# Bias of the attention values: from the evacuation of V to a bias operand on the attention's result

### Which function is being tuned?

```python
# x: 4 x 512 x 256, 16 heads of 16; ctx: 4 x 512 x 128
h = layernorm(x)
v  = heads(h @ Wv + bv);     y  = softmax(causal(q k^T * scale)) @ v
vc = heads(ctx @ Wcv + bcv); y += softmax(qc kc^T * scale) @ vc
x = x + tanh(g_xattn) * (y @ Wp + bp)
x = x + tanh(g_ffn) * moe(layernorm(x))     # 1 shared and 8 routed experts, 2 a token
```

### What was edited?

ScalarE copies the values out of PSUM as they are, in its own order of work. A new load on ScalarE's queue brings the two value biases with the columns over the partitions, in elements of 4 bytes; VectorE adds the two once after the projections, and ScalarE's copy of YT takes the sum as a bias operand.

```diff
--- before.py
+++ after.py
@@ -96,6 +96,8 @@
         row_sb = sb("row_sb", [P, 3 * DM + 2])
         rowb = row_sb[:, 0:3 * DM].rearrange("p (t c) -> p t c", t=3)
         gates_g = row_sb[:, 3 * DM:3 * DM + 2]
+        value_biases = sb("value_biases", [P, 2, KT])
+        value_bias = sb("value_bias", [P, KT])
         tanh_g = sb("tanh_g", [P, 2])
         warm = sb("warm", [P, 1])
         ffn_c = sb("ffn_c", [P, 1])
@@ -245,6 +247,7 @@
         shared_w_in, expert_w_in = sem("shared_w_in"), sem("expert_w_in")
         tanh_ready, tbp_ready, ffn_c_ready = sem("tanh_ready"), sem("tbp_ready"), sem("ffn_c_ready")
         table_warm = sem("table_warm")
+        value_biases_in, value_bias_ready = sem("value_biases_in"), sem("value_bias_ready")
         stats_done, aggr_done, rstd_step, xn_ready = sem("stats_done"), sem("aggr_done"), sem("rstd_step"), sem("xn_ready")
         tr_done, trT_ready, mm_done = sem("tr_done"), sem("trT_ready"), sem("mm_done")
         split_high, split_rest, split_low = sem("split_high"), sem("split_rest"), sem("split_low")
@@ -481,6 +484,9 @@
             act.dma_start(wproj[:, 2], w_proj[:, 2]).then_inc(proj_in[2], 16)
             act.dma_start(wcross, w_cross).then_inc(proj_in[4], 16)
             act.dma_start(wp_sb[:], w_out).then_inc(late_in, 16)
+            act.dma_start(value_biases[:], row_params[0:2 * DM].rearrange("(t k p) -> p t k", t=2, k=KT),
+                          allow_slow_non_contiguous=True).then_inc(
+                value_biases_in, 16)
             act.dma_start(wg_sb[:], Wg.rearrange("(k p) n -> p k n", p=P)).then_inc(late_in, 16)
             for s, n in ((exp_done, EXP0), (o_copied, OC0), (xT_ready, XT0), (hT_ready, HT0)):
                 act.sem_inc(s, n)
@@ -510,6 +516,9 @@
                     if last and i == 3:
                         high_rows(0, 0, 0)
                     if kind == "value":
+                        act.wait_ge(mm_done, len(OUTPUTS) * b + i + 1)
+                        act.copy(V[:, b, 1 - t, 2 * half:2 * half + 2, :].rearrange("p t c -> p (t c)"),
+                                 ps[:, MM_BANK + (len(OUTPUTS) * b + i) % MM_RING]).then_inc(value_ready, 1)
                         continue
                     s = NSPLIT * b + n
                     r = s % SPLIT_RING
@@ -568,8 +577,12 @@
 
                 act.wait_ge(misc_ready, MR0 + job(b, "prev", name) + 1)
                 k = int(name[-1])
-                to = YT if name[:2] == "yt" else xTs[b - 1]
-                act.copy(to[:, k], ps[:, 0 if b == BATCH and k else MISC_BANK]).then_inc(misc_free, 1)
+                bank = ps[:, 0 if b == BATCH and k else MISC_BANK]
+                if name[:2] == "yt":
+                    act.wait_ge(value_bias_ready, 1)
+                    act.activation(YT[:, k], bank, ACT.Identity, bias=value_bias[:, k:k + 1]).then_inc(misc_free, 1)
+                else:
+                    act.copy(xTs[b - 1][:, k], bank).then_inc(misc_free, 1)
 
             def router_exp(b):
                 act.wait_ge(misc_ready, MR0 + job(b, "prev", "logits") + 1)
@@ -679,7 +692,7 @@
                                       ALU.subtract, ALU.mult).then_inc(xn_ready, 1)
 
             def projections_batch(b, last):
-                n = m = 0
+                n = 0
                 for i, (kind, t, half) in enumerate(OUTPUTS):
                     if i == 2 and not last:
                         first_stats(b + 1)
@@ -691,13 +704,7 @@
                         unit_max(b - 2, b - 2, k)
                     bank = ps[:, MM_BANK + (len(OUTPUTS) * b + i) % MM_RING]
                     if kind == "value":
-                        dve.wait_ge(mm_done, len(OUTPUTS) * b + i + 1)
-                        if b == 0 and m == 0:
-                            dve.wait_ge(row_params_in, 16)
-                        dve.tensor_tensor(V[:, b, 1 - t, 2 * half:2 * half + 2, :],
-                                          bank.rearrange("p (t c) -> p t c", t=2),
-                                          rowb[:, t:t + 1].to_broadcast([P, 2, DM]), ALU.add).then_inc(value_ready, 1)
-                        m += 1
+                        continue
                     else:
                         s = NSPLIT * b + n
                         dve.wait_ge(split_high, s + 1)
@@ -802,6 +809,8 @@
             dve.wait_ge(bias_in, 16)
             for b in range(BATCH):
                 projections_batch(b, b == BATCH - 1)
+            dve.wait_ge(value_biases_in, 16)
+            dve.tensor_tensor(value_bias[:], value_biases[:, 0], value_biases[:, 1], ALU.add).then_inc(value_bias_ready, 1)
             dve.wait_ge(tanh_ready, 1)
             dve.tensor_scalar(tbp[:], rowb[:, 2], tanh_g[:, 0:1], None, ALU.mult).then_inc(tbp_ready, 1)
```

### What does the profiler show before the change?

One profiled execution on the slowest core, in us unless ns is written; L12 is line 12 of the kernel. 1 busy time (PEld: TensorE's weight loads), 2 busy tenths in 40 slices (PEclk: granted clock), 3 DMA queues, 4 the chain that ended last, 5 costly groups with the idle time before them and its releaser, 6 DMA issues.

```text
span 822.4 us, 12282 instructions
## 1 busy us (share of the span) xinstructions
PE 773.2 (94%) x4012; PEld 395.1 (48%) x4013; DVE 436.8 (53%) x653; ACT 394.0 (48%) x815; POOL 236.4 (29%) x277
## 2 busy tenths in 40 slices
PE   3998989999999999999999989998999999999993
PEld 1554533333443435343343446555656566656562
DVE  1669897777788676777866126632222222222220
ACT  1443257767767776777767951110232333333331
POOL 2785441211122121221113120473032323232322
PEclk9999999999999999999999999999899999999997
DMA  8486663433432234343220044584123232323221
GB/s 235 150 233 189 161 193 92 98 98 98 105 85 63 68 82 105 99 99 85 65 55 2 9 140 168 167 281 165 35 45 45 45 45 45 45 45 46 44 45 19
DMA packets 58031, 80.06 MB, mean 97 GB/s; under 512 B 8192, under 2 KB 44800, under 8 KB 57984
## 3 DMA queue, kind: packets, MB, share of 16 engines
q1 hardware_dynamic: 49408, 68.13, 29.9%
q0 software_dynamic: 7152, 9.34, 7.0%
q10 hardware_dynamic: 1424, 1.98, 1.0%
HBM read 49.86 MB, written 29.56 MB: 97 GB/s over the span
## 4 chain that ended last, share of the span: by engine, by line
PE 80%; DVE 7%; ACT 5%; issue 4%; DMA 2%; POOL 1%; SPq 0%; DVEq 0%; ACTq 0%; POOLq 0%
PE ps L1357 16%; PE ps L1221 12%; PE ps L1207 12%; PE ps L1371 8%; PE ps L1192 7%; PE ps L1380 7%; DVE maxes L726 4%; PE ps L1167 4%; ACT arena L550 3%; PE ps L1389 3%; PE ps L1364 2%; PE ps L1259 2%; PE ps L1235 1%; PE ps L1346 1%; PE ps L1195 1%
## 5 line engine op out<-in xcount | busy, mean ns | idle before, releaser
L550 ACT ACTIVATE arena<-ps 128x512 f32<-128x512 f32 (+3 forms) x512 | 252.1, 520 | 97.3 <-PE ps L1207 90.6
L726 DVE TENSOR_REDUCE maxes<-ps 128x2 f32<-128x1024 f32 (+3 forms) x256 | 255.1, 1022 | 73.6 <-PE ps L1195 59.2
L1207 PE MATMUL ps<-arena 98*128 98x512 bf16 (+3 forms) x512 | 168.8, 344 | 10.1 <-ACT arena L550 3.8
L1357 PE MATMUL ps<-arena 128*128 x312 | 147.5, 596 | 0.0
L1192 PE MATMUL ps<-arena 96*128 96x512 bf16 (+3 forms) x512 | 139.3, 340 | 3.9 <-DVE maxes L726 3.2
L1207 PEld LDWEIGHTS ps<-arena 98*128 98x128 bf16 x512 | 48.3, 97 | 153.8 <-ACT arena L550 129.5
L1221 PE MATMUL ps<-arena 128*32 128x512 f32 (+3 forms) x1024 | 115.9, 524 | 2.6 <-issue 1.2
L1101 POOL DMA_INDIRECT out<-arena x39 | 60.6, 1553 | 190.3 <-ACT arena L642 187.2
L887 DVE SCALAR_TENSOR_TENSOR arena<-arena,ps 128x512 f32<-128x512 f32 x39 | 26.8, 688 | 139.1 <-ACT arena L631 139.1
L1047 POOL TENSOR_SCALAR_AFFINE_SELECT arena<-arena 128x512 f32<-128x512 f32 x64 | 40.6, 635 | 156.2 <-ACT arena L550 156.2
L1357 PEld LDWEIGHTS ps<-arena 128*128 128x128 f32 x312 | 55.8, 191 | 41.9 <-issue 40.4
(11 more groups left out here) (139 smaller groups left out, 735.7 us busy)
## 6 DMA issues: line engine op xcount, KB each, us to landing
stacks<-arena SPq DMA_DIRECT2D x32, 384.0 KB, 2.6
arena<-stacks SPq DMA_DIRECT2D x64, 192.0 KB, 3.6
arena<-in_We SPq DMA_DIRECT2D x24, 512.0 KB, 8.5
arena<-stacks SPq DMA_DIRECT2D x64, 128.0 KB, 3.5
arena<-routed_rows SPq DMA_DIRECT2D x39, 129.0 KB, 2.1
arena<-stacks SPq DMA_DIRECT2D x64, 64.0 KB, 3.7
routed_rows<-pad SPq DMA_DIRECT2D x9, 387.0 KB, 4.6
xall<-in_x SPq DMA_DIRECT2D x4, 512.0 KB, 8.9
```

Of the source, the lines that this page charges most:

```text
L550: act.activation(prob[:, v % 4, h, q0:SEQ], ps[:, b_bank(b, g, h)[0], q0:SEQ], ACT.Exp, scale=SCALE).then_inc(exp_done, 1)
L726: dve.tensor_reduce(maxes[:, r, y, 2 * pair:2 * pair + 2, qt], ps[:, slot:slot + 2, 0:keys], AX, ALU.max).then_inc(a_maxed, 1)
L1207: pe.matmul(ps[:, bank, q0:SEQ], stk[0:STACKED, g, 2 * y + 1, h, P * j:P * j + P], stk[0:STACKED, g, 2 * y, h, q0:SEQ], start=True, stop=T ...
L1357: mm = pe.matmul(ps[:, 1 + 2 * m + r % 2], xT[:, r % 2, k], w13[:, e, m, k], start=k == 0, stop=k == KT - 1)
```

### How fast was the old version?

| | |
|---|---|
| time, median of 3 runs | 825.69 us (823.3 to 829.02) |
| profiled execution, its own time | 824.11 us |
| its span | 822.4 us |
| PE (TensorE) busy | 773.2 us, 94% |
| DVE (VectorE) busy | 436.8 us, 53% |
| ACT (ScalarE) busy | 394.0 us, 48% |
| POOL (GpSimd) busy | 236.4 us, 29% |
| values out of PSUM (L697, DVE) | 16 operations, 680 ns each |
| copies with a bias out of PSUM (L519, ACT) | 32 operations, 688 ns each |

### Did it help?

The edit hardly moved the run time (-0.41%).

The changed kernel takes 820.59 us in the median (818.38 to 826.55, 22 runs) against 824.77 us of the kernel before: ratio 0.9959, 95% interval 0.9945 to 0.9974. By the ratio that is 3.4 us less (2.1 to 4.5), by the medians 4.2.

What follows compares the result with a forecast made beforehand. Gain only from the head, paced by TensorE in batches 0 and 1, VectorE in 2 and 3: 0.8, 1.8 and 1.2 make 3.8 us, less biased copies and load, 3 us net: 822.7 us, range 819 to 826.5.

Steps and rivals of the forecast that it cites:

- Batch 0: Head, batch 0: TensorE waits for the first evacuation behind VectorE's four normalizing operations; ScalarE would be free, about 0.8 us.
- Batch 1: Head, batch 1: TensorE sets the pace; not among the three places said to count, so no gain named.
- Batches 2 and 3: Head, VectorE-paced: four evacuations between maxima go; VectorE's step 2.3 us instead of 3.0, TensorE needs 2.55; 1.8 us.
- The end: Before attention at 114.50 us: ScalarE copies the last pair (113.02 us) once the product is there; about 1.2 us.
- the last thing: Step in the end's 1.2 us: the pair at 113.02 us is last before attention; the rest ended at 113.11.
- What goes back: Loss: 0.1 us for each biased copy of YT, and something for the new load of 4-byte elements.
- The way to the other side: Start of head: strided load of 2 to 3 us delays ScalarE's first copy and first product, PSUM or GpSimd cancels gain: 827 us.
- the net of 3.0 us: Whole kernel: 3.8 us gained in three places of the head, less what goes back; 822.7 us expected.

### Why was the prediction right in its sum and wrong in single steps?

The main cause: VectorE, which works in order, no longer has the sixteen evacuations of the values in its sequence, and TensorE and the row maxima wait less for it in the projections, which from the fourth remainder of a split product on are 2.26 us shorter in the trace after. With all copies put back on VectorE, still plain and with the bias still added to the attention's result, the kernel took 825.66 us, no less than the kernel before, measured beside it (825.19); with ScalarE copying it took 820.59, against 824.77. With TensorE's two pauses filled by products that nobody reads, so that its granted clock stayed up, the same difference was 2.96 us (822.96 and 820.00). By the ratios the gain is 3.4 us without the fillings (2.1 to 4.5) and 3.2 with them, by the medians 4.2 and 3.0; so 0.2 to 1.2 us may be the clock's, a part that the intervals do not set apart from zero.

- **Batch 0** was put at 0.8 us, because TensorE waits for values that stand behind VectorE's normalizing. Measured from the fourth to the ninth remainder: 1.03 us, and much the same in every pair of kernels that differs there (14.38 to 14.40 us against 13.37 or 13.38). Batch 1, put at nothing, gave 0.27.
- **Batches 2 and 3** were put at 1.8 us: four copies at 0.45 us, VectorE's step of 3.0 us against 2.55 that TensorE needs. This step failed in its size: with ScalarE in these batches alone, the projections from batch 1 on were 0.94 us shorter. The 3.0 us add the lengths of a copy and two maxima; by their starts (70.00 and 72.86 us) the step was 2.86, as neighbours overlap in the trace, so the same sum gives 0.31 a copy and 1.2 us in all. The mechanism was there: the first copy of a pair fell away in full (four maxima in 4.6 us without a gap), then VectorE was idle 0.39 us for TensorE's scores. What was won (0.7 us by the start of the next maxima) also had to pass the narrower maxima behind them, which wait for products already: 0.93 us instead of 0.69. Some 0.5 us a batch were left.
- **The end** was put at 1.2 us, with the last pair of copies as the last thing before attention. Against the profiled execution it gave 0.43. The step that failed is "the last thing": behind the pair, VectorE also makes tbp (the output bias times a tanh of ScalarE) before it takes the first maxima. In the changed kernel it waits 0.72 us for the tanh and spends 1.31 us on tbp; with both moved ahead, the stretch from VectorE's last remainder of a split product to the first product with the values went from 7.11 to 6.24 us.
- **What the end could also be worth** the prediction did not see. With the last pair alone put back on VectorE the kernel took 824.19 us, and that stretch 10.60 instead of 7.11 us. Two things meet there. tbp then starts together with GpSimd's memset of 128x2048, or 0.8 us ahead of it, and takes 1.96 us or, once, 2.73 us. In the profiled execution of the kernel before it began as far ahead of the memset and took 0.99. Where it met the memset the stretch is 8.85 us even with TensorE's pause filled and its clock up, 1.3 more than in that execution (7.54). The Trainium skill, "Trainium Architecture — The Big Picture", section "What this means for kernel authors", says that VectorE and GpSimd share a port pair by an exclusive lock; the rows agree: in all ten traces tbp ended 0.14 to 0.15 us behind a GpSimd operation (117.46 and 117.31 in one), the memset where it was long. And TensorE pauses 2.42 us instead of 1.11, after which the granted clock fell to 1.2 GHz, its lower level, in three of four traces, and in none of the four with the shorter pause. In the traces of the two filled kernels the stretches are 8.85 and 7.11 us, so the 2.96 us above are not the projections alone: this meeting of tbp and memset is in them as well.
- **What goes back** was put at 0.8 us (biased copies, the load). The biased copies do take 0.68 us instead of 0.59, but from GpSimd's third copy of the values (149.51 us in the trace before) to its last one attention takes 305.93 us before and 305.90 after: nothing went back there. The Trainium skill, "ScalarE: Activation LUTs", section "What ACT_TABLE_LOAD costs", puts a pointer operand at some 93 ns; the trace agrees (684 against 591 ns). The way to the other side, a strided load that holds up ScalarE's first copy, did not come: in the trace after, its issue took 1.06 us and not the 2 to 3 that were feared (a length that no row behind the prediction has), and all issues ended 0.6 us ahead of that copy.

So the net of 3.0 us came out near 3.4, with the batches overrated by 0.4 us (2.6 against 2.24 measured), a give-back that did not happen, and an end worth between 0.4 and 3.5 us by what it meets. The place was right, and so was the mechanism in the projections; that the sum came so close is in part luck, as these errors cancel.

Left open: with ScalarE taking the last pair alone the kernel took 825.62 us, no less than the kernel before beside it (825.47), although its trace shows the short pause and the short stretch. Taking the last pair away from ScalarE lost time; giving it that pair alone gained none that the times show. Near 575 us, where TensorE waits for routed rows, the granted clock was low for about 3 us in five traces and about 7 us in three others; what decides that was not found, nor how often tbp meets the memset in the kernel before.

### What carries over to other kernels?

An in-order engine on the path pays for every operation in its sequence. Moving evacuations to an engine that only waits there therefore pays where another engine waits behind them, and only up to that engine's own pace: read that pace, from starts and not from added lengths, before taking the moved time as gain. Look at what stands between the moved work and the next stage on the same engine (here a tanh and a small product), since it becomes the limit at once, and at what GpSimd does in the same moment. When two kernels differ by under half a per cent, compare their stages by the same operations in both traces, and fill the pauses of TensorE in both to see what is left without the clock.

### What did the runs show of the hardware?

A pause of TensorE can cost more than its length: in the trace with the last pair on VectorE the granted clock fell to half after a pause of 2.42 us, stayed there for about 7 us, and the stretch to the first product with the values was 10.60 us. With all copies on VectorE and the same pause the clock was low for about 3 us, and the stretch was 8.84 us, as with the pause filled (8.85). Of the runs of kernels whose trace has the pause of 2.42 us, 53 of 105 had a mean granted clock of 0.989 or below over the whole kernel; with 1.11 us it was 9 of 54, and with the pauses filled none of 20. Seven idle products in one pause and five in another made the kernel before 2.7 us faster by the medians (825.64 and 822.96). The Trainium skill, "TensorE: Matmul & The Clock Gate", section "What's actually happening", says that the default state is throttled and that activity releases the throttle; the traces agree in so far as the clock of 0.50 came behind pauses, and not where idle products filled them.

VectorE's product tbp (128x256) took 0.76 us behind a GpSimd operation of 0.61 us, 1.31 beside one of 1.16, and 1.96 or 2.73 us when GpSimd's memset of 128x2048 (1.81 us) came in ahead; it ended 0.14 to 0.15 us behind GpSimd's end each time. VectorE's sum of 128x2, 0.15 us, took 0.85 beside a GpSimd operation of 1.15 us.
